# First chunk of a DLRM tower: selection matmuls four units ahead in four PSUM banks, and unread matmuls ahead of the first block

### What is the reference?

```python
def _cin_layer(X0, Xi, W, b):                     # W: (H=128, F0*Fi), F0 = 39, D = 16
    Wr = W.reshape(H, F0_, Fi)
    return jnp.einsum('hjk,bjd,bkd->bhd', Wr, X0, Xi) + b[None, :, None]
e = jnp.stack([tbl_0[ids[:, 0]], ..., tbl_38[ids[:, 38]]], axis=1)
X0 = Xi = e
for W, b in Ws:                                   # three layers
    Xi = _cin_layer(X0, Xi, W, b); res.append(Xi.sum(axis=2))
h = relu([concat(res), dense_ctx] @ W_top1 + b_top1)
y = relu(h @ W_top2 + b_top2) @ W_top3
```

### What was edited?

The shifted rows of the first chunk go to four banks in turn, `ps_t[5]`, `ps_y`, `ps_t[0]`, `ps_t[1]`; the last two are free once ScalarE has copied the turned rows out of them (`x0_set`). Shifts 2 and 3 are issued right after the first unread matmuls, and in the loop the shift of unit m+4 stands ahead of the sum of unit m. After the last sum of the first chunk six unread matmuls into `ps_t[2]` are added ahead of `block_of(0, ...)`.

```diff
+BUSY_LAST = 6
+        shift_banks = (ps_t[5], ps_y, ps_t[0], ps_t[1])
...
-                dve.tensor_tensor(z[:, t % Z_RING, :], spare_banks[m % 2][0:PAIRS, :], x0_copies[:, 0, :],
+                dve.tensor_tensor(z[:, t % Z_RING, :], shift_banks[m % len(shift_banks)][0:PAIRS, :],
+                                  x0_copies[:, 0, :],
                                   ALU.mult).then_inc(z_set, 1)
...
-            def busy(n):
+            def busy(n, to):
                 for _ in range(n):
-                    pe.matmul(ps_x1[:, :], w0_hi[:, 0, :], w1_hi[0:PAIRS, 0:CHUNK], start=True, stop=True)
+                    pe.matmul(to[:, :], w0_hi[:, 0, :], w1_hi[0:PAIRS, 0:CHUNK], start=True, stop=True)
...
-            busy(BUSY_TURNED)
+            busy(BUSY_TURNED, ps_x1)
...
             def first_shift(m):
                 t = FIRST_UNITS[m]
-                if m > 1:
-                    pe.wait_ge(z_set, m - 1)
+                if m >= len(shift_banks):
+                    pe.wait_ge(z_set, m - len(shift_banks) + 1)
+                elif m > 1:
+                    pe.wait_ge(x0_set, m - 1)
                 else:
                     pe.wait_ge(w1_split, W1_PIECES - 1 + m)
-                to = spare_banks[m % 2][0:PAIRS, :]
+                to = shift_banks[m % len(shift_banks)][0:PAIRS, :]
...
             layer0(0, 0, X0_TURN_AT)
-            busy(BUSY_FIRST)
+            busy(BUSY_FIRST, ps_x1)
+            first_shift(2)
+            first_shift(3)
             for m in range(UNITS):
-                if m + 2 < UNITS:
-                    first_shift(m + 2)
+                if m + 4 < UNITS:
+                    first_shift(m + 4)
                 first_sum(m)
             pe.wait_ge(z_cross_in, 16)
             pe.matmul(ps_x1[:, :], w0_lo[:, LAST, :], z_lo[:, LAST % Z_RING, :], start=False,
                       stop=True).then_inc(z_used, 1)
             pe.wait_ge(w1_split, W1_PIECES)
+            pe.wait_ge(x0_set, ETR)
+            busy(BUSY_LAST, ps_t[2])
             block_of(0, True, True)
```

### What did one profiled run look like?

The page is one execution under the profiler, slowest core; times in us unless marked ns, Lnnn a source line. Parts: engine busy times, 40 slices in busy tenths (PEclk is TensorE's granted clock), DMA queues, the critical chain, the costliest instruction groups (busy, mean ns, idle before and its releaser), DMA issues. The chain is left out here.

```text
span 1327.1 us, 26021 instructions
## 1 busy us (share of the span) xinstructions
PE 1256.7 (95%) x5796; PEld 1012.9 (76%) x5796; DVE 1129.8 (85%) x2799; ACT 1071.0 (81%) x3087; POOL 892.8 (67%) x790
## 2 busy tenths in 40 slices
PE   0799999999999999999999999999999999999999
PEld 0377777877778787887778777887778877887776
DVE  0479999799988998899997999889988999989980
ACT  3269889789877898789887898788887999879872
POOL 7678769775886668784787659875686845544420
PEclk9989999999999999999999999999999999999999
DMA  7132133121322123221322223221331212211100
GB/s 237 19 90 70 37 80 75 47 62 49 75 66 52 49 63 77 57 57 39 86 68 50 53 52 81 64 54 37 77 76 47 62 44 79 62 53 44 38 17 1
DMA packets 77588, 81.06 MB, mean 61 GB/s; under 512 B 39259, under 2 KB 45999, under 8 KB 76850
## 3 DMA queue, kind: packets, MB, share of 16 engines
q1 hardware_dynamic: 65386, 74.00, 19.8%
q0 software_dynamic: 12032, 5.13, 3.5%
HBM read 11.96 MB, written 0.00 MB: 9 GB/s over the span
## 5 line engine op out<-in xcount | busy, mean ns | idle before, releaser
L683 ACT ACTIVATE terms<-ps_t,x_t 128x128 f32<-128x128 f32 x2560 | 866.2, 558 | 127.2 <-PE ps_t L1072 71.8
L857 DVE SCALAR_TENSOR_TENSOR dve_sum<-ps_t,x_t,dve_sum 128x128 f32<-128x128 f32 x1920 | 546.9, 344 | 78.3 <-PE ps_t L1072 72.0
L1070 PE MATMUL ps_t<-w_hi,x_hi 128*128 128x512 f32 (+1 forms) x1280 | 526.0, 411 | 17.3 <-DVE terms L857 6.3
L1071 PE MATMUL ps_t<-w_lo,x_hi 128*128 128x512 f32 (+1 forms) x1280 | 498.6, 390 | 5.1 <-issue 5.1
L1072 PE MATMUL ps_t<-w_hi,x_lo 128*128 128x512 f32 (+1 forms) x1280 | 498.9, 390 | 0.0
L360 POOL TENSOR_TENSOR z_lo<-z,z_hi 117x512 fp32r<-117x512 f32 (+1 forms) x216 | 280.9, 1301 | 258.9 <-ACT z_hi L627 256.8
L832 DVE TENSOR_REDUCE x<-terms 128x64 f32<-128x1408 f32 x256 | 412.3, 1611 | 0.0
L489 POOL DMA_INDIRECT emb<-in_tbl,ids_cur x273 | 266.5, 976 | 58.9 <-issue 45.8
L1070 PEld LDWEIGHTS ps_t<-w_hi,x_hi 128*128 128x128 f32 x1280 | 241.7, 189 | 79.7 <-DVE terms L857 14.8
L350 POOL TENSOR_TENSOR z<-x_shifted,x_copies 117x512 f32<-117x512 f32 x215 | 280.0, 1302 | 28.4 <-DMA x_shifted<-x 27.4
L1072 PEld LDWEIGHTS ps_t<-w_hi,x_lo 128*128 128x128 f32 x1280 | 241.0, 188 | 57.5 <-issue 6.1
(11 more groups left out here) (148 smaller groups left out, 693.6 us busy)
## 6 DMA issues: line engine op xcount, KB each, us to landing
x_shifted<-x SPq DMA_DIRECT2D x651, 78.0 KB
x_copies<-x SPq DMA_DIRECT2D x93, 78.0 KB
emb<-in_tbl,ids_cur POOLq DMA_INDIRECT x273
x_diag<-x_t SPq DMA_DIRECT2D x256, 9.8 KB
y_sb<-in_w SPq DMA_DIRECT2D x1, 2496.0 KB, 10.0
w_sb<-in_w SPq DMA_DIRECT2D x1, 2496.0 KB, 16.2
x<-x SPq DMA_DIRECT2D x8, 312.0 KB
z_lo<-z_hi POOLq DMA_DIRECT2D x32, 78.0 KB
```

Source lines behind the costliest of these rows:

```text
L683: ins = act.activation(terms[:, s % 2, :, JB * n + x], ps_t[place_of("bank", p)][:, H * x:H * (x + 1)], ACT.Copy, scale=x0_t[:, s, j:j + 1])
L857: dve.scalar_tensor_tensor(to, t_j, x0_t[:, s, j:j + 1], b1_sb[:, :] if n == 0 else mine, ALU.mult, ALU.add).then_inc(dve_steps, 1)
L1070: pe.matmul(ps, x1_hi[:, cols], w1_hi[:, js], start=True, stop=False)
L1071: pe.matmul(ps, x1_hi[:, cols], w1_lo[:, js], start=False, stop=False)
```

### How long did it take before?

| | |
|---|---|
| median of 3 runs | 1326.89 us (1326.43 to 1328.93) |
| profiled execution, its own time | 1328.99 us |
| its span | 1327.1 us |
| TensorE busy | 1256.7 us (95%) |
| VectorE / ScalarE / GpSimd busy | 1129.8 (85%) / 1071.0 (81%) / 892.8 us (67%) |
| granted TensorE clock, mean | 0.996 of full |

### Faster or slower?

The edit hardly moved the run time (+0.29%).

| | before | after |
|---|---|---|
| median | 1327.07 us (18 runs, 1324.96 to 1328.93) | 1330.98 us (18 runs, 1328.12 to 1332.94) |
| ratio | | 1.0029, 95% interval 1.0021 to 1.0036 |
| profiled execution: own time, span | 1328.99, 1327.1 us | 1332.94, 1330.9 us |

The kernel became 3.9 us slower. The two profiled executions lie 1.9 and 2.0 us above the medians of their kernels, so they can be set beside each other, but a tenth of a microsecond in either means little.

The account below looks back on a forecast made before the run. It took the block to start only when x1 of the first chunk is made, with TensorE full from then on. Gains 1.1 + 2.3 - 0.3 = 3.1 us gave 1323.7 us, range 1320.8 to 1327.3.

Parts of the forecast that it names:

- Shifts ahead: First chunk: products wait less for their shifts, so the last low parts start 1.0 to 1.2 us earlier; gain 1.1 us.
- Clock: Start of the second layer's block: six filling matmuls bring the full clock back near there; gain 2.3 us, at most 2.8.
- Cost of the fillers: Ahead of the block: six matmuls at low clock take 2.6 us against a 1.66 us wait; 0.3 us in the sum.
- Time won here should reach the end: First chunk into the block: nothing parallel hides a delay and TensorE is full afterwards, so gains there should shorten the whole.
- The way to the other side: Clock falls anyway, fillers delay the block 0.9 us, early start meets unmoved transfers and GpSimd work: about 1329 us; slower 0.08.

### Why was the prediction wrong?

The prediction was 1323.7 us, 3.1 us faster; it came out 3.9 us slower, at 1330.98 us. The main cause is one that the prediction did not have at all: the place of TensorE's loop in the blocks of 16384 bytes in which its code is fetched. The six added matmuls are, with their weight loads, 12 instructions ahead of a loop of 1536 (counted in the built program). After each of the five jumps back TensorE ran out of its first block 12 instructions sooner and then waited for the second block: 8.5 us of such pauses instead of 5.1 in the two profiles. In the changed kernel's profile the pauses of the jumps themselves were 1.3 us shorter in sum, and after the longest of the second pauses, 2.03 us, the clock fell to 1.2 GHz for 3.4 us; the loss in the medians is there without such a fall. That the place is the cause is shown from both sides. The kernel before with nothing but 12 idle instructions at its head took 1331.33 us; the changed kernel with 244 more, which makes 256 or one whole block, took 1327.89 us beside 1327.85 us of the kernel before. The Trainium skill, page "Runtime: NRT & Kernel Launch", section "Instruction fetch mechanics", says that code is refilled in blocks of 16 KiB, 256 instructions, and that a taken branch to a block that is not at hand stalls for its fetch. The traces agree, with 16384 bytes for each of the 64 fetches, the old time back at 256 instructions, and pauses of 0.8 to 2.0 us at the jumps. Read beside the diff, the section raises the question that the prediction did not ask: where does the loop lie now?

Point by point:

- Shifts ahead (the products were to wait less for their shifted rows), 1.1 us expected: nothing came, the last low parts start at 67.19 instead of 67.24 us. The products of VectorE did come earlier, but the chain does not run through them. The high part of the fifth unit waits for the third sum, and the shifts put ahead of that sum moved the high part from 64.4 to 65.3 us. The prediction named this wait and gave it no size. With the shifts alone the kernel took 1327.03 us beside 1326.94 us.
- Clock, 2.3 us expected from the six unread matmuls: the clock was up in the changed kernel, and from the block's start to the second chunk's first unit it took 4.02 us instead of 6.60 (the stretch that took 5.62 us at the low clock took 3.1 at the full one, not the 2.8 of the prediction), but the fillers are not needed for that. The fall from 2.4 to 1.2 GHz just after 68 us is in the one profile that was read, not in every execution. In the kernel before with 12 idle instructions at its head, without fillers, the clock stayed at full there and the block started at 71.50 us, as with them (71.47 us); with 36 idle instructions it fell at 68.5 us and was full again when the block started at 73.20 us. And a fall costs less at the end than where it stands: executions of the kernel before with a mean clock of 0.997 or less, which takes about 7 us at half the clock, have a median span of 1326.2 us against 1325.7 us on one chip (9 and 8 executions) and 1326.15 against 1324.65 us on another (4 and 12), 0.5 and 1.5 us more. Such executions were 6 of 39 with the fillers and 19 of 57 without; whether the fillers make them rarer no run settles.
- Cost of the fillers, 0.3 us expected: none at the full clock. Six matmuls take 1.55 us in a wait that was 1.66 us.
- "Time won here should reach the end": this step failed too. It was read from TensorE's full busy time after 80 us. When TensorE came 3.9 us earlier (1.3 us at the block's start, 2.6 us from the clock) it ran empty instead: in the profile of the changed kernel it is busy for 26.55 of the 30 us from 80 to 110 us, where it was 29.98, and x1 of the third chunk begins at 141.52 us in both. GpSimd and the issue of transfers on SyncE did not move: GpSimd's work and its gathers run from about 76 to 101 us in either kernel, and a product waits until 84.1 or 84.2 us for its shifted rows in both. With both let go earlier, x1 of the second chunk came 2.3 us sooner in the profile. That this carries to the end is likely and not shown, since the medians, 1321.86 and 1323.25 us, have intervals that overlap.
- The way to the other side was named as the early start running into transfers and GpSimd work that did not move. That happened, but it only ate the gain: with the loop put back to its old place by 244 idle instructions the changed kernel was as fast as the kernel before. The loss has another cause.

At equal position of the code the whole change is worth nothing measurable: ratio 0.9998 (0.9989 to 1.0007) at the old place, and 0.9963 with the change against 0.9967 without it at a third place, each against the kernel before on its own chip.

### What carries over to other kernels?

In a kernel with a loop that an engine jumps back through, an edit ahead of the loop is two changes: its work, and the move of the loop within its blocks of code. Before such an edit is judged, pad the engine's program at its idle head until the loop lies as before, or find the best place first: here 36 idle instructions made the kernel before 4.8 us faster, more than the change could have brought. A full engine is no proof that it is the limit: with those 36 instructions all pauses at the jumps went, 11.5 us in the profile of the kernel before, but the profiled span fell by 6.6 us and the median by 4.8 us, since new waits for VectorE, 4.7 us in all, took part of it back. Ask which engine's sequence would not move if this one came earlier.

### What did the runs show of the hardware?

- The loop of 1536 TensorE instructions was either fetched anew at each jump, 9 blocks of 16384 bytes a time, or not at all, by its place alone: 64 blocks of code in the kernel before, 19 with the loop moved by 36 instructions (from 29 instructions ahead of the edge of a block to 7 behind one), with and without the change. The Trainium skill, page "Runtime: NRT & Kernel Launch", section "Instruction fetch mechanics", gives TensorE a buffer of 2048 instructions; that a loop of 1536 can stay in it fits the 19, and the 64 show that it need not. Which block is dropped, and when, no run here shows.
- Where the loop was fetched again, the jump instruction took 3.7 to 4.2 us in the kernel before, of which the matmuls still queued left a pause of 0.94 to 1.47 us, and a second pause of 0.75 to 1.26 us followed. With 36 idle instructions and no block fetched again it took 0.21 to 0.23 us, and TensorE went on without a pause. The profile puts four of these five first pauses down to ScalarE; in the jump of 518.53 us the first matmul, at 522.96, followed the end of the jump instruction at 522.66 us.
- The kernel before showed a fall of the granted clock to 0.50 for 10.24 us in one execution, and with 12 idle instructions at its head none at that place, with the same matmuls there; a pause of 1.02 us ahead of it was in both.
- Falls of the clock also stood behind long pauses at a jump: it was down for 3.4 us behind a pause of 2.03 us in the changed kernel and behind one of 1.91 us in the kernel before with 12 idle instructions, but not behind a pause of 2.04 us in the latter.
